# Retrieval attention in slots: query projections cut in halves over two slots each, and three small reorderings

**Profile.** The page is one execution under the profiler, slowest core; times in us unless marked ns, Lnnn a source line. Parts: engine busy times, 40 slices in busy tenths (PEclk is TensorE's granted clock), DMA queues, the critical chain, the costliest instruction groups (busy, mean ns, idle before and its releaser), DMA issues. The chain is left out here.

```text
span 1826.6 us, 25884 instructions
## 1 busy us (share of the span) xinstructions
PE 1438.8 (79%) x4964; PEld 695.0 (38%) x4984; DVE 1593.8 (87%) x4695; ACT 1298.8 (71%) x2809; POOL 1150.2 (63%) x2147
## 2 busy tenths in 40 slices
PE   6776888998899799889989979998769032218998
PEld 3522433454344344344445534443334011103443
DVE  5667888999999899999989999998955988999887
ACT  2226788999889899888889988888884042345665
POOL 0036788999899899889889998989862320020000
PEclk9888899999999999999989999999979556558999
DMA  7200000000000100000100000010021202000000
GB/s 242 115 0 25 22 1 1 1 1 24 1 1 2 48 1 1 24 1 1 49 1 2 1 1 1 1 47 1 1 93 69 92 1 101 26 0 0 29 28 36
DMA packets 20966, 49.99 MB, mean 27 GB/s; under 512 B 3776, under 2 KB 6336, under 8 KB 18368
## 3 DMA queue, kind: packets, MB, share of 16 engines
q1 hardware_dynamic: 16576, 45.62, 6.7%
q10 hardware_dynamic: 4224, 2.66, 0.5%
HBM read 36.72 MB, written 11.53 MB: 26 GB/s over the span
## 5 line engine op out<-in xcount | busy, mean ns | idle before, releaser
L650 POOL TENSOR_SCALAR a_pooled<-X,a_tau 128x512 f32<-128x512 f32 x768 | 518.4, 692 | 0.0
L1035 DVE BATCH_NORM_STATS2 a_state<-a_pooled 128x6 f32<-128x512 f32 x768 | 503.7, 686 | 1.5 <-POOL a_pooled L650 1.5
L746 PE MATMUL a_score_ps<-kT,xi 128*128 128x512 f32 x768 | 419.3, 663 | 78.3 <-DVE X L1026 43.1
L757 PE MATMUL a_value_ps<-a_wT,v 128*128 128x512 f32 x768 | 350.4, 599 | 0.0
L1026 DVE TENSOR_SCALAR_CACHE_REDUCE X<-a_score_ps 128x512 f32<-128x512 f32 x384 | 260.2, 678 | 99.9 <-PE a_score_ps L746 96.6
L689 PE MATMUL a_turn_ps<-a_ident,X 128*128 128x128 f32 x1536 | 254.1, 293 | 85.1 <-POOL X L671 59.4
L833 ACT ACTIVATE a_wT<-a_turn_ps 128x1024 f32<-128x1024 f32 x192 | 195.3, 1017 | 158.7 <-PE a_turn_ps L689 152.7
L810 ACT ACTIVATE a_summed<-X,a_ntau 128x512 f32<-128x512 f32 x384 | 273.4, 712 | 10.3 <-DVE a_ntau L955 7.1
L689 PEld LDWEIGHTS a_turn_ps<-a_ident,X 128*128 128x128 f32 x1536 | 182.0, 148 | 249.6 <-issue 142.5
L1031 DVE BATCH_NORM_STATS2 a_state<-a_clipped 128x6 f32<-128x512 f32 x384 | 257.9, 676 | 8.1 <-ACT a_clipped L803 8.1
L667 POOL TENSOR_SCALAR X<-X,a_ntau 128x512 f32<-128x512 f32 x384 | 259.5, 693 | 8.5
(11 more groups left out here) (198 smaller groups left out, 1852.9 us busy)
## 6 DMA issues: line engine op xcount, KB each, us to landing
raw<-in_L_ffn_W_dram SPq DMA_DIRECT2D x8, 1024.0 KB, 5.0
X<-in_x_dram SPq DMA_DIRECT2D x4, 1024.0 KB, 18.6
scratch_zT<-p_zT SPq DMA_DIRECT2D x4, 1024.0 KB, 4.4
a_zq<-scratch_zT SPq DMA_DIRECT2D x4, 1024.0 KB, 4.9
a_x<-in_x_dram SPq DMA_DIRECT2D x4, 1024.0 KB, 5.1
X<-in_ctx_dram SPq DMA_DIRECT2D x1, 4096.0 KB, 13.5
out_dram<-f_result SPq DMA_DIRECT2D x16, 256.0 KB, 2.0
scratch_x<-a_x SPq DMA_DIRECT2D x3, 1024.0 KB, 4.6
```

The source lines that it names most:

```text
L650: pool.tensor_scalar(pooled[:, (n + t) % POOL_RING, :], X[:, (g - j) % H, t, :], HUGE, tau[:, g % 2, j - 1, t:t + 1], ALU.min, ALU.max).th ...
L746: pe.matmul(score_ps[:, t % 2, :], xi[:, c, t * P:(t + 1) * P], kT[:, c, :], start=True, stop=True).then_inc(scores_done, 1)
L757: last = pe.matmul(value_ps[:, 0, :], v[:, n, c * HD:(c + 1) * HD], wT[:, n, :], start=n == 0, stop=n == NC - 1)
L1035: vec.bn_stats(early_stats[:, (j - 1) * QT + t, :], pooled[:, (before("pool", g) + k) % POOL_RING, :])\
```

**Timings so far.**

| what | value |
|---|---|
| median of 3 executions | 1826.53 us (1824.37 to 1830.91) |
| the profiled execution: time, span | 1828.49 us, 1826.6 us |
| busy over the span: PE, DVE, ACT, POOL | 1438.8 (79%), 1593.8 (87%), 1298.8 (71%), 1150.2 (63%) us |
| score matmuls (L746), values (L757) | 768 each, 8 to a slot |
| transposes of weights (L689) | 1536, 16 to a slot |
| query projection (L773), output projection (L787) | 248 and 192, 8 to a slot that has one |
| granted PE clock, slices 17 to 32 of 40 | 0.9 to 1.0 of full speed |

**Task.**

```python
Q = layernorm(hidden, g_state, b_state) @ Wq.T            # 2048 tokens, 8 heads x 128
xi = Q.reshape(B, S, H, hd).transpose(0, 2, 1, 3)
for _ in range(NUM_STEPS):                                # 3
    scores = jnp.einsum('bhsd,hnd->bhsn', xi, K) * beta   # against 512 memory rows
    w = entmax15(scores)
    xi = jnp.einsum('bhsn,hnd->bhsd', w, V)
out = xi.transpose(0, 2, 1, 3).reshape(B, S, H * hd) @ Wo.T
```

**Change tried.**

1. Query projections. A head's projection (four matmuls that add up in one bank) is cut into two halves in two neighbouring slots. They start at slot 14 of a quarter's count instead of 18 and so fill 16 slots; the output projections start at 6 instead of 7. Each of the 24 slots then has either half a query projection or half an output projection. The projection bank's hand-over between the two kinds is now a count on `o_taken` that begins at 1.
2. DVE. The third score tile is taken behind the first two pooled statistics, not before them; the start of tau comes behind the first clipped statistic; the small operations are spread otherwise among the large ones.
3. ACT. The pass that makes the first sums, and the late root, stand between the two squares of the transposed weights; the query's copy comes behind the second square; the two roots of the early program stand apart.
4. POOL. Two waits ahead of a refinement share one gate instruction instead of one each.

```diff
-FIRST_LOOP = 15
+FIRST_LOOP = 14
-EARLY_AFTER = (2, 1, 1, 1, 1)
+EARLY_AFTER = (1, 1, 1, 1, 1, 1)
-LATE_AFTER = (1, 1, 1, 2, 0, 2, 1, 1, 1)
-QPROJ = 18
-OPROJ = 7
+LATE_AFTER = (1, 1, 1, 2, 2, 1, 1, 1)
+QPROJ = 14
+OPROJ = 6
+def q_part(slot):
+    if slot < H - 1:
+        return slot + 1, range(DC)
+    n = (slot - QPROJ) % PERIOD
+    if n < 2 * H and 1 <= (slot - QPROJ) // PERIOD + 1 < QUARTERS:
+        return n // 2, range(DC // 2 * (n % 2), DC // 2 * (n % 2) + DC // 2)
+    return None, range(0)
 def q_head(slot):
-    if slot < H - 1:
-        return slot + 1
-    h = (slot - QPROJ) % PERIOD
-    return h if h < H and 1 <= (slot - QPROJ) // PERIOD + 1 < QUARTERS else None
+    h, parts = q_part(slot)
+    return h if DC - 1 in parts else None
...
-                for c in range(DC):
+                for c in parts:
                     last = pe.matmul(proj_ps[:, 0, :], wqT[:, h, c, :], zq[:, c, :],
                                      start=c == 0, stop=c == DC - 1)
-                last.then_inc(q_done, 1)
+                if c == DC - 1:
+                    last.then_inc(q_done, 1)
...
@@ POOL @@
-            def wait_for(kind, semaphore, count):
-                pool.wait_ge(semaphore, count)
+            def wait_for(kind, *counts):
+                for semaphore, count in counts:
+                    pool.wait_ge(semaphore, count)
                 pool.tensor_tensor(gate[:, kind, :], ones[:, :], ones[:, :], ALU.add)
...
@@ ACT, def slot @@
-                if g >= H:
-                    take_query(g - 1, trip)
-                if active(g, VALUES):
-                    square(g, trip, 1)
                 if EVENTS["late"](g - 1):
                     late_root(g - 1, trip)
                 if active(g, 3):
-                    act.wait_ge(early_steps, early(g - 1, trip))
-                    for t in range(0, 2):
-                        sum_tile(g, trip, t)
+                    sum_first(g, trip, 0)
+                if active(g, VALUES):
+                    square(g, trip, 1)
+                if g >= H:
+                    take_query(g - 1, trip)
+                if active(g, 3):
+                    sum_second(g, trip, 0)
+                    sum_first(g, trip, 1)
+                    sum_second(g, trip, 1)
...
@@ DVE, def slot @@
-                main += [lambda k=k, jt=jt: take_pooled(g, trip, *jt, k) for k, jt in enumerate(tiles)]
+                stats = [lambda k=k, jt=jt: take_pooled(g, trip, *jt, k) for k, jt in enumerate(tiles)]
+                main = main[:2] + stats[:2] + main[2:] + stats[2:]
...
+                main += [lambda t=t: take_clipped(g, trip, t) for t in range(QT) if active(g, 4)]
                 if active(g, 0):
-                    main.append(lambda: start_tau(g, trip))
-                main += [lambda t=t: take_clipped(g, trip, t) for t in range(QT) if active(g, 4)]
+                    main.insert(2, lambda: start_tau(g, trip))
```

More of the change, by code:

```diff
@@ L539, in attend @@
         ntau = sb("a_ntau", [P, 2, 3, QT])
-        gate, ones = sb("a_gate", [P, 6, QT]), sb("a_ones", [P, QT])
+        gate, ones = sb("a_gate", [P, 4, QT]), sb("a_ones", [P, QT])
         early_sums, late_sums = sb("a_early_sums", [P, W, 2]), sb("a_late_sums", [P, 2, W, 2])
@@ L615, in _ @@
                 if q:
-                    sp.wait_ge(o_taken, QT * q)
+                    sp.wait_ge(o_taken, QT * q + 1)
                     sp.dma_start(io["x1"][q - 1], x1[:, :, :]).then_inc(x1_out, 16)
@@ L637, in _, with raise_to @@
             pool.wait_ge(pool_ready, 1)
-            def wait_for(kind, semaphore, count):
-                pool.wait_ge(semaphore, count)
+            def wait_for(kind, *counts):
+                for semaphore, count in counts:
+                    pool.wait_ge(semaphore, count)
                 pool.tensor_tensor(gate[:, kind, :], ones[:, :], ones[:, :], ALU.add)
-            def raise_to(g, trip, j, n):
+            def raise_to(g, trip, j, n, semaphore, count):
+                counts = [(semaphore, count)]
                 if n + QT > POOL_RING:
-                    wait_for(j - 1, pooled_used, before("pool", g, trip, n - before("pool", g) + QT - POOL_RING))
+                    counts.append((pooled_used, before("pool", g, trip, n - before("pool", g) + QT - POOL_RING)))
+                wait_for(j - 1, *counts)
                 for t in range(QT):
@@ L655, in slot @@
                 if active(g, 1):
-                    wait_for(2, tau_started, before("start", g, trip))
-                    raise_to(g, trip, 1, n)
+                    raise_to(g, trip, 1, n, tau_started, before("start", g, trip))
                     n += QT
                 if active(g, 2):
-                    wait_for(3, early_steps, early(g - 1, trip))
-                    raise_to(g, trip, 2, n)
+                    raise_to(g, trip, 2, n, early_steps, early(g - 1, trip))
                 if not active(g, WEIGHTS):
@@ L664, in slot @@
                 c = (g - WEIGHTS) % H
-                wait_for(4, late_steps, late(g - 1, trip))
+                wait_for(2, (late_steps, late(g - 1, trip)))
                 for t in range(QT):
@@ L668, in slot @@
                                        ALU.add, ALU.mult).then_inc(weights_added, 1)
-                wait_for(5, weights_added, before("weights", g, trip, QT))
+                wait_for(3, (weights_added, before("weights", g, trip, QT)))
                 for t in range(QT):
@@ L704, in slot @@
                     values(g, trip)
-                if q_head(g) is not None:
+                if q_part(g)[0] is not None:
                     queries(g, trip)
@@ L761, in queries @@
             def queries(g, trip):
-                h = q_head(g)
-                pe.wait_ge(zq_in, trip * 16 + ((g - QPROJ) // PERIOD + 2) * 16)
-                if h > 0:
+                h, parts = q_part(g)
+                if parts[0] == 0:
+                    pe.wait_ge(zq_in, trip * 16 + ((g - QPROJ) // PERIOD + 2) * 16)
                     if g:
                         pe.wait_ge(q_taken, before("qproj", g, trip))
-                else:
-                    pe.wait_ge(x_in, trip * 16 + 16)
-                for c in range(DC):
+                    if h == 0:
+                        pe.wait_ge(o_taken, trip * QT + 1)
+                for c in parts:
                     last = pe.matmul(proj_ps[:, 0, :], wqT[:, h, c, :], zq[:, c, :],
                                      start=c == 0, stop=c == DC - 1)
-                last.then_inc(q_done, 1)
+                if c == DC - 1:
+                    last.then_inc(q_done, 1)
             def output_half(k, g, trip):
@@ L784, in output_half @@
                 elif k % 2 == 0:
-                    pe.wait_ge(o_taken, trip * QT + (g // PERIOD - 1) * QT + t)
+                    pe.wait_ge(o_taken, trip * QT + (g // PERIOD - 1) * QT + (t + 1))
                 for h in range(4 * (k % 2), 4 * (k % 2) + 4):
@@ L804, in clip, with sum_first, sum_second @@
                                      bias=ntau[:, g % 2, 1, t:t + 1]).then_inc(clip_done, 1)
-            def sum_tile(g, trip, t):
+            def sum_first(g, trip, t):
                 if before("sum", g) + t:
                     act.wait_ge(sum_steps, sums_made(g, trip, 2 * t))
+                if t == 0:
+                    act.wait_ge(early_steps, early(g - 1, trip))
                 nc.scalar.activation(summed[:, :], X[:, (g - 3) % H, t, :], ACT.Relu, bias=ntau[:, g % 2, 0, t:t + 1],
                                      accum_out=late_sums[:, g % 2, t, 0:1]).then_inc(sum_steps, 1)
+            def sum_second(g, trip, t):
                 act.wait_ge(sum_steps, sums_made(g, trip, 2 * t + 1))
@@ L824, in early_root, with early_quart @@
                 nc.scalar.activation(root[:, :], early_sums[:, :, 1], ACT.Sqrt).then_inc(rooted, 1)
+            def early_quart(g, trip):
                 act.wait_ge(rooted, early_roots(g, trip, 1))
@@ L863, in slot @@
                 if active(g, 3):
-                    sum_tile(g, trip, 2)
+                    sum_first(g, trip, 2)
                 if EVENTS["early"](g):
@@ L867, in slot @@
                 if active(g, 3):
-                    sum_tile(g, trip, 3)
+                    sum_second(g, trip, 2)
+                if EVENTS["early"](g):
+                    early_quart(g, trip)
+                if active(g, 3):
+                    sum_first(g, trip, 3)
+                    sum_second(g, trip, 3)
             def evacuate(g, trip):
@@ L889, in _ @@
             vec.memset(tau[:, :, :, :], 0.0).then_inc(cleared, 1)
+            vec.memset(zmax[:, :], 0.0).then_inc(o_taken, 1)
             vec.wait_ge(cleared, 6)
+            vec.wait_ge(o_taken, 1)
             def halves(tiles):
```

**Estimate beforehand.** TensorE was taken to bound projection slots before, VectorE's 12.0 us plus small waits the spread slots after. 1826.5 less 46 us (43 from 25 empty slots, 3 from 24 query slots) gave 1781; forecast 1782 us, 8 in 10 within 1764 to 1808.

**Effect.** Faster: a run takes 4.0% less time than it did.

The changed kernel takes 1752.93 us (median, 1752.6 to 1755.49) against 1826.31 us for the kernel before beside it: a ratio of 0.9598, 95% interval 0.9578 to 0.9618.

The account below looks back on a forecast made before the run.

Parts of the forecast that it names:

- the reorderings on VectorE and ScalarE I count as nothing: The new order of work on VectorE and ScalarE was given no gain or cost in the forecast sum.
- The expected gain of the spreading: Between first and last projections, 25 slots without a projection go away, at 1.7 us each: 43 us.
- more work on TensorE would keep its clock: In spread slots, half a projection, some 1.8 us, fills most of TensorE's pause, so the clock should stay up.
- The slow pattern: Slots without a projection take 13.8 to 14.0 us, with TensorE idling 1.29 us and its granted clock averaging 0.89.
- the slot whose rows were read: A slot without a projection, 14.0 us between starts of tau, said to lose about 1.8 us against 12.2.
- The floor: VectorE's 12.0 us plus small waits should bound the spread slots; a VectorE-bound slot was put near 12.2 us.
- a slot of 12.5 us: Slot with a projection: 40 TensorE records, against 128 records in a 40 us window, make 12.5 us.
- TensorE's 39.81 busy microseconds of 40: In the window at 680 us, at full clock, taken to show that TensorE bounds slots with a projection.
- The eight transposes of 2.08 us: After TensorE's pause in a slot without projection, eight transposes take 2.08 us where the next eight take 1.33.
- The four score records: In a slot without projection they take 3.33 us, listed with a granted clock averaging 0.89.

**Why the prediction was right in its direction and wrong in its cause and size.**

The kernel became 73.4 us faster because of the new order of work on VectorE and ScalarE, not because the projections were spread. With the order alone, and the projections left where they had been, the kernel took 1749.8 us, as fast as the whole change; with the spreading alone it took 1847.5 us, 1% slower than before. That the kernel got faster, as forecast, was luck: the gain came from what the forecast counted as nothing, and what it built on costs 19 us when it is done alone.

- **The step that failed: "the reorderings on VectorE and ScalarE I count as nothing."** VectorE sets the pace (in the changed kernel it is busy for 11.82 of the 11.90 us of a slot with half a query projection), and before the change it stood still in most slots: in 76 of the 87 slots from 8 to 94 it waited for the third of four score tiles. It asked for that tile right behind the second, while TensorE, which makes eight transposes between the second and the third and has two score banks, was not yet done with it; that cost 0.47 us even in slots where TensorE was busy for nearly all the time. The profile's waits for score tiles add up to 96.6 us before and 36.8 after. Two statistics that were ready anyway now fill this time, and in none of those slots is the third tile waited for.
- **Two waits stood behind each other.** VectorE's denominator needs a root from ScalarE, and ScalarE made it behind a square that waits for TensorE's transposes. With VectorE's order changed alone, the wait for scores went down by 64 us and the wait for the root went up by 79: 1818.6 us. With ScalarE's changed alone, the wait for the root went down to 11.2 us and the scores still cost 100.9: 1816.4 us. Only both together free VectorE; putting one of them back into the changed kernel costs 56 us (the third tile's place) or 103 us (ScalarE's order). The kernel with the order alone also has the merged gates, which take two instructions of 0.20 us out of each slot on GpSimd; GpSimd is idle for about 0.9 us of an empty slot there, and what the gates are worth was not measured.
- **The expected gain of the spreading was not there.** The forecast took some 13.9 us for each of 25 slots without a projection, 43 us to be gained in all, and held that more work on TensorE would keep its clock. The slow pattern was real, but not in every slot: of the 39 empty slots of the kernel before, 21 had a granted clock of 0.88 and took 13.74 us, and 18 had 0.98 to 1.00 and took 12.36; the slot whose rows were read was one of the long ones. And half a projection more was neither enough nor needed. With the spreading alone the clock still fell in 15 of the 48 slots with half a projection, which took 14.03 us; with the order alone all 39 empty slots ran at full granted clock and took 11.82 us, with TensorE busy for 34.0 of 40 us. An estimate from these means: some 29 us of the gain (21 x 1.38) are falls of the clock that no longer come, and some 21 us (39 x 0.54) the shorter slot at full clock. TensorE's pauses in an empty slot shrank with VectorE's waits: 0.64 us for GpSimd's weights where it was 1.29, some 0.4 us for the score banks where it was 0.95. That the shorter pauses are what kept the clock up was seen in these rows, and not isolated.
- **The floor was set too high.** The forecast made VectorE's 12.0 us a slot, and with them the 12.2 us that it took for the least, out of 38.45 busy microseconds in 40 and a slot of 12.5 us, which it had from counting matmul records. From its first score eviction to the next one's, that slot was 12.33 us long, and the same share of it is 11.85 us: what a slot now takes, with VectorE busy all the time. TensorE's 39.81 busy microseconds of 40 were no floor either: with the order alone its slots with a whole projection went from 12.40 to 12.09 us. Even VectorE's 11.85 us hold a stall of about half a microsecond in most slots (last section), so its busy time is not all work.
- **Misread evidence.** The eight transposes of 2.08 us were read as TensorE at its lower clock. The granted clock over them was 1.00, and they take 2.08 us in the changed kernel too, because GpSimd's weights come to them one tile at a time. The four score records right behind them, 3.33 us, were rightly read as slowed: the granted clock over them was 0.54.
- **What the spreading does.** With the old order it makes the kernel slower (the kernel that shows it also had the query's copy behind the second square): the wait for the root grew from 29.8 to 47.6 us, and a turn of the slots' loop, which comes twice, takes 18.6 us of a slot where it took 14.6. With the new order it is worth nothing net: query slots take 11.90 us where whole projections take 12.09, but the slot at each of the two turns of the loop takes 17.6 us, against 14.4 to 14.5 in the kernel with the new order alone. Why a turn costs more there is open: VectorE stands idle for 5.5 us at each, and the trace names no producer. The change moved the loop's first slot together with the projections, and no kernel took the two apart.

**What to carry to other kernels.**

On the engine that sets the pace, look at what it waits for in every iteration, even where another engine is fully busy, and put ready work in front of the late operand. When that wait goes, ask at once which wait was hidden behind it: here the first fix was worth 8 us alone, the second 10, and the two together, with two gates fewer on GpSimd, 78. Before filling an idle engine with work, look for the same slot elsewhere in the trace, and take its mean, not the worst example.

**What was not expected of the hardware.**

A VectorE instruction on 8 columns can last as long as a GpSimd instruction on 512. In the changed kernel the difference of the two early roots, both read from SBUF (L965), takes 0.17 us in some slots and 0.64 in most; the profile's timeline shows it together with GpSimd:

```profile
1193.92 1.37 POOL L661 TENSOR_SCALAR a_pooled<-X,a_tau 128x512 f32<-128x512 f32 x2
1193.99 0.64 DVE L965 TENSOR_TENSOR a_state<-a_root,a_quart 128x8 f32<-128x8 f32 x1
```

It starts just after the first of the two GpSimd instructions (0.69 us each) and ends as that one ends, at 1194.6. All 72 long ones of the 97 end so, within 0.03 us of a GpSimd instruction's end. In the kernel before it was the start of tau that was held (median 0.494 us, 91 of 96 long); in the changed kernel that one mostly falls between two GpSimd instructions (at 1191.04 us one ends within 0.02 us of its start) and takes 0.155 us, and the stall has moved to the difference of the roots. The Trainium skill, page "SBUF — State Buffer", section "Who interferes with whom", says that VectorE and GpSimd share one pair of SBUF ports, that a VectorE instruction with two SBUF inputs contends with a GpSimd instruction that reads SBUF, as one in a two-port mode contends with GpSimd, and that whoever issues first holds the pair for its whole instruction; these traces agree, with 0.64 us against 0.17. That the start of tau, which has one input, was in a two-port mode is shown by no run. The profile counts such a stall as busy time.
